# The last mixture-of-experts stage over gathered blocks of 128 tokens, edge counts summed in three parts, and a degree column added with its tile's sums

## The chip, the cores and the metric

The kernel runs on one core of one Trainium2 chip, as one launch. The metric is the device time of the core in microseconds (us); lower is better. The engines are named as in the profile: PE (matrix products, with PEld for its weight loads), DVE (vector), ACT (activation), POOL (gather and scatter transfers among others) and SP (issues most of the plain transfers).

## The reference

A graph of 3125 nodes with 256 features goes through four layers. Each layer adds a graph operation of the normalised x, and then a feed-forward operation of the normalised x. Two of these eight operations, and one detail of a third, matter here.

The last one, the feed-forward part of layer 3, is a mixture of 8 experts, of which each token uses the 2 with the highest router scores. The reference computes every expert for every token and multiplies by weights that are zero for six of the eight:

```python
logits = jnp.einsum('bsd,de->bse', xn, Wr) + br
top_vals, top_idx = jax.lax.top_k(logits, K)          # K = 2
w = jax.nn.softmax(top_vals, axis=-1)
w_full = jnp.einsum('bsk,bske->bse', w, jax.nn.one_hot(top_idx, E, dtype=w.dtype))
for e in range(E):                                    # E = 8, hidden width 512
    h = jax.nn.gelu(jnp.einsum('bsd,dh->bsh', xn, W1[e]) + b1[e], approximate=False)
    y_e = jnp.einsum('bsh,hd->bsd', h, W2[e]) + b2[e]
    y = y + y_e * w_full[..., e, None]
```

The graph part of layer 2 is the similarity stage: each edge (row, col) carries tanh(h[row] . h[col]), the messages are summed per row, and the sum is divided by the row's number of edges:

```python
alpha = jnp.tanh(jnp.sum(h[row] * h[col], axis=1))
out = jax.ops.segment_sum(h[col] * alpha[:, None], row, num_segments=num_nodes)
deg = jax.ops.segment_sum(jnp.ones_like(alpha), row, num_segments=num_nodes)
out = out / jnp.clip(deg, 1.0, None)[:, None]
return EPS * h + (1.0 - EPS) * out
```

The graph part of layer 0 is an attention over edges with a sum per destination node; the kernel counts each node's edges on the way (layer 1 needs that degree).

## The kernel before

All of x stays in SBUF as 25 tiles of 128 nodes (`R.x`, shown as `x_all` in the trace), beside its normalised form (`R.xn`, `xn_all`) and that form transposed (`R.xt`, `xt_all`). The kernel is a string of stages. Each opens its own buffers and semaphores (`Stage`), gives every engine its own instruction stream, and ends with a barrier of all engines, so no stage overlaps the next. Within a stage the order on each engine is the order of the code, and semaphores tie the engines together. Everything here is fp32.

**The last experts** (`experts`, called from `l3_ffn`, buffers `l3f_experts_*`). SP loads both weight sets of all 8 experts, 16 transfers of 512 KB (L545, L546), and the biases (L547, L549). PE waits for all of them. Then it walks over 25 tiles and, in each, over 8 experts. `hidden` makes the hidden values of one expert, transposed, with 8 matmuls of 128 columns (L573), weights as the stationary operand; ACT adds the bias and takes the gelu in four pieces of 128x128 (L622); 4 matmuls of 256 columns make the output (L588); DVE multiplies it by that expert's gate and adds it to x (L651). PE starts the next expert's `hidden` before the output of this one, with two PSUM banks for each. Once a tile it also turns the gates (L596) and multiplies them by the second biases (L600), which DVE adds (L664). After the last tile `store` writes x out.

**The similarity stage** (`similarity_gnn`, buffers `l2g_*`). For each of 25 column tiles jt, SP loads the counts of edges between all nodes and that tile, `cnt`, 1600 KB in two alternating slots (L1761). The 25 row tiles come in 7 groups q, six of 4 tiles and one of 1 (`JG`). For a group PE makes the dot products (`dot`, L1779, two matmuls of 128 columns per tile), ACT takes tanh (L1813), DVE multiplies by the counts (L1834), and PE adds the weighted rows up (`multiply_group`, L726, one matmul of 256 columns per tile). PE issues `dot` of group q+1 ahead of `multiply_group` of q. After the seventh group DVE sums the counts over all 25 row tiles in one reduction (L1839); PE turns these into the number of edges per node by a matmul with one column (L1793); DVE divides and adds to x (L1844 to L1850). PE waits for that last matmul (`out_ready`) before it frees the slot and goes on with the next tile.

**The edges of layer 0** (`hgt_edges`, buffers `l0g_edges_*`). 128 blocks of 512 edges, sorted by destination tile, run through a pipeline of gathers (L2776), one-hot matmuls and sums. `merge` adds a block's 261 columns of sums to the tile's: one column to `R.deg` (L2983) and 260 to `S.acc` (L2984).

**How fp32 matmuls read.** In the trace one fp32 matmul is two records, a transposition one.

## Time and profile before

| | |
|---|---|
| runs timed | 9985.02 us and 9925.31 us, median 9955.17 us |
| profiled execution | 9953.71 us, of which the traced span is 9951.7 us |
| instructions in the span | 152971 |
| mean granted PE clock | 0.787 of full speed |
| last DVE instruction of the last experts | starts at 9935.54 us |
| write-out of x issued | 9937.03 us and 9937.47 us |

The span is what the trace covers, from the first to the last instruction, and 2.0 us lie around it. The two timed runs differ by 0.6%. In a timeline row the first number is the start in us from the start of the span, the second the length; a bracket at the end gives the idle time before it and what ended it. "x16" means that so many records are merged into the row. In a row of stretches ("windows") each engine has its busy time and, in brackets, its records; then come the granted PE clock (1.00 is 2.4 GHz, 0.50 is 1.2 GHz), the share of the DMA engines in use, and GB/s.

### The profile page before, as it was taken

To read this page: it belongs to the slowest core of one execution; us is meant where nothing else is said; L and a number is where in the kernel's file an instruction comes from. 1 tells how busy PE (TensorE), PEld (TensorE's weight loads), DVE (VectorE), ACT (ScalarE), POOL (GpSimd) and SP (SyncE) were. 2 spreads that over 40 slices of the span, in tenths; PEclk is the share of its full clock that TensorE was granted. 3 is DMA by queue.
4 is the path that set the end of the run, shared out by engine and by line. 5 is a ranking of instruction groups with operands and counts; after the bars stand their busy time and mean duration, and the time that the engine had idled before them with its cause. 6 is when DMAs were issued, how large, how long until landed. Compare 5 with 4: busy or idle time off the path is not lost. (4 is left out here: it accounts for less than half of the span.)

```text
span 9951.7 us, 152971 instructions
## 1 busy us (share of the span) xinstructions
PE 8089.8 (81%) x39091; PEld 5788.6 (58%) x39092; DVE 5304.1 (53%) x13642; ACT 4303.5 (43%) x13895; POOL 3760.6 (38%) x3839
## 2 busy tenths in 40 slices
PE   4886888874566497778888979799979989995999
PEld 2333444444555375357776658666656656663998
DVE  4426777756777501213444651377757767775111
ACT  0025666631111022111115653487767867773333
POOL 3764333304666372000005530266545636651000
PEclk9997777787877698769885559877777877775999
DMA  1044444441111031002111120133433333332000
...
DMA packets 464761, 598.86 MB, mean 60 GB/s; under 512 B 250003, under 2 KB 369174, under 8 KB 454680
## 3 DMA queue, kind: packets, MB, share of 16 engines
...
## 5 line engine op out<-in xcount | busy, mean ns | idle before, releaser
L1436 POOL DMA_INDIRECT l3g_e_rows<-l3g_rows,l3g_e_records x1536 | 1487.6, 968 | 930.7 <-PE l3g_e_sums L1506 472.5
L1506 PE MATMUL l3g_e_sums<-l3g_e_rows,l3g_e_one_hot 128*128 128x260 f32 x3072 | 1157.2, 542 | 3.4 <-ACT l3g_e_rows L1554 2.5
L1583 DVE TENSOR_REDUCE l3g_e_block_max<-l3g_e_masked 128x2 f32<-128x1024 f32 x768 | 903.2, 1217 | 122.7 <-PE l3g_e_masked L1495 111.6
L1506 PEld LDWEIGHTS l3g_e_sums<-l3g_e_rows,l3g_e_one_hot 128*128 128x128 f32 x3072 | 777.2, 264 | 209.9 <-issue 21.5
L449 POOL DMA_INDIRECT edge_counts<-l0f_experts_total,l0f_experts_idx x416 | 642.4, 1544 | 411.0 <-issue 253.1
L1554 ACT ACTIVATE l3g_e_rows<-l3g_e_rows 128x64 f32<-128x64 f32 x3072 | 775.4, 335 | 12.5
L2776 POOL DMA_INDIRECT l0g_edges_rows<-hgt_rows,l0g_edges_records x512 | 485.2, 948 | 734.5 <-PE l0g_edges_sums L2828 605.2
L1454 PEld LDWEIGHTS l3g_e_spread<-l3g_dst_max,l3g_e_one_hot_turned 128*128 128x128 f32 x3072 | 424.9, 214 | 228.8 <-issue 228.4
L2887 ACT ACTIVATE l0g_edges_rows<-l0g_edges_rows 128x64 f32<-128x64 f32 x2048 | 514.4, 334 | 4.2
L1454 PE MATMUL l3g_e_spread<-l3g_dst_max,l3g_e_one_hot_turned 128*128 x3072 | 459.0, 276 | 41.1 <-ACT l3g_e_one_hot_turned L1559 22.6
L622 ACT ACTIVATE l0f_experts_hT<-l0f_experts_ph,l0f_experts_b 128x128 f32<-128x128 f32 x400 | 125.3, 364 | 815.2 <-PE l0f_experts_ph L573 815.2
L902 POOL DMA_INDIRECT edge_records<-se_records,se_positions x416 | 403.9, 971 | 167.5 <-issue 126.2
L460 PE MATMUL l0f_experts_pk<-ident,l0f_experts_key_wide 128*128 128x128 f32 x420 | 94.4, 365 | 456.8 <-DVE l0f_experts_key_wide L477 456.8
L1495 PE MATMUL l3g_e_masked<-l3g_e_codes_turned,row_codes 32*128 32x512 bf16 x1536 | 453.1, 419 | 0.0
L1531 ACT ACTIVATE xn_all<-xn_all,l3g_e_correction x1536 | 405.5, 337 | 71.1 <-issue 64.5
L1436 POOL DMA_INDIRECT l2f_e_rows<-l2f_rows,l2f_e_records x352 | 332.2, 944 | 268.9 <-PE l2f_e_sums L1506 165.4
L573 PE MATMUL l3f_experts_ph<-xt_all,l3f_experts_w 128*128 (+1 forms) x3200 | 394.9, 277 | 45.9 <-ACTq L616 45.9
L573 PEld LDWEIGHTS l3f_experts_ph<-xt_all,l3f_experts_w 128*128 128x128 f32 x3200 | 387.5, 193 | 64.8 <-ACTq L616 46.0
L622 ACT ACTIVATE l3f_experts_hT<-l3f_experts_ph,l3f_experts_b 128x128 f32<-128x128 f32 x800 | 228.7, 369 | 450.3 <-PE l3f_experts_ph L573 450.3
L651 DVE SCALAR_TENSOR_TENSOR x_all<-l3f_experts_py,gates,x_all 128x256 f32 x200 | 96.7, 484 | 608.9 <-PE l3f_experts_py L588 608.9
L488 DVE SCALAR_TENSOR_TENSOR l0f_experts_same<-l0f_experts_pk,l0f_experts_key,l0f_experts_earlier 128x512 f32<-128x512 f32 x416 | 310.4, 746 | 185.9 <-POOLq L454 185.9
L1834 DVE TENSOR_TENSOR l2g_weights<-l2g_tanh,l2g_cnt 128x512 f32<-128x512 f32 (+1 forms) x175 | 111.1, 635 | 526.6 <-ACT l2g_tanh L1813 424.6
...
## 6 DMA issues: line engine op xcount, KB each, us to landing
...
l0g_edges_rows<-hgt_rows,l0g_edges_records POOLq DMA_INDIRECT x512
```

The costliest lines, as they stand in the source:

```text
L449: self.nc.gpsimd.indirect_dma_start(out=self.table[:, :], in_=self.total[:, b, a:a + 1], in_offset=None, compute_op=ALU.add, out_offset=ba ...
L573: ins = nc.tensor.matmul(ph[:, e % 2, h * P:(h + 1) * P], w1s[:, e, c, h * P:(h + 1) * P], R.xt[:, c, ds(i * P, P)], start=(c == 0), stop= ...
L902: self.nc.gpsimd.indirect_dma_start(out=self.rec[:, :], in_=self.recs[:, c, :], in_offset=None, out_offset=bass.IndirectOffsetOnAxis(ap=se ...
L1436: nc.gpsimd.indirect_dma_start(out=Gt[:, k, a, 0:ROW_W], out_offset=None, in_=S.table[:, :], in_offset=bass.IndirectOffsetOnAxis(ap=recs[: ...
L1454: ins = nc.tensor.matmul(pd[:, a * 8:(a + 1) * 8], hotT[:, k % ROWS4, a * P:(a + 1) * P], S.dn[:, ds(t, 1), :].rearrange("p a c -> p (a c) ...
L1495: ins = nc.tensor.matmul(pu[:, h, :], R.codes[:, h, :], zt[:, k % 2, :], start=True, stop=True)
L1506: ins = nc.tensor.matmul(po[:, 0:HF1], hot[:, k % ROWS4, a], Gt[:, k, a, 0:HF1], start=(a == 0), stop=(a == CHUNKS - 1))
L1531: ins = nc.scalar.activation(a[:, h], a[:, h], ACT.Copy, scale=corr[:, k % ROWS4, h:h + 1])
L1554: ins = nc.scalar.activation(r, r, ACT.Copy, scale=Gt[:, k, a, h * (F + 1) + F:(h + 1) * (F + 1)])
L1583: nc.vector.tensor_reduce(tm[:, k % 2, 2 * half:2 * half + 2], pu[:, 2 * half:2 * half + 2, :], AX_X, ALU.max).then_inc(max_read, 1)
L2776: nc.gpsimd.indirect_dma_start(out=Gt[:, k, a, 0:HGT_W], out_offset=None, in_=S.table[:, :], in_offset=bass.IndirectOffsetOnAxis(ap=recs[: ...
L2887: ins = nc.scalar.activation(r, r, ACT.Copy, scale=rows_of(k)[:, a, h, F:F + 1])
```

## The change

**Last experts.** `sparse_experts` takes the place of `experts` in `l3_ffn` alone; the other two mixtures keep the old code. It computes for each token only its two experts.

- SP first writes `R.xn` to DRAM (`rows`), then loads the weights as before, and both biases repeated over all 128 partitions (into the space of `R.xt`), 2 MB and 1 MB. PE waits for all of it before the first block.
- DVE marks which experts a token uses; two matmuls with 200 columns count them ahead of each token; running sums, rounded up to 128 for each expert, give every choice a place in a list of NB = 56 blocks of 128 places (the highest number that can be needed, and always all 56 are computed). For the 50 pairs of tile and first or second choice DVE makes one-hot matrices and PE multiplies them (112 columns), which puts token number and gate at the places.
- For each block POOL gathers 128 rows from `rows`. PE turns them (2 transpositions), ACT keeps them; 2 matmuls of 512 columns with the tokens stationary make the hidden values; DVE adds the bias, ACT takes the gelu; PE turns the result (4), ACT keeps it; 4 matmuls of 256 columns make the output; DVE adds the second bias and multiplies by the gate; SP writes 128 rows to `results`. The steps of four blocks are interleaved on each engine. PE and DVE read the numbers of eight blocks' experts into registers at a time.
- When all blocks are stored, POOL gathers for each tile the results of the first and the second choice, 50 gathers of 128 rows, and DVE adds them to x.

**Similarity stage.** The reduction over 25 tiles becomes three over 8 tiles each, behind groups 1, 3 and 5 on DVE. The last tile is not reduced: PE now does four matmuls of one column instead of one, three on the partial sums and one on the last tile's counts themselves.

**Edges of layer 0.** Degree and sums become one buffer with 261 columns per tile, so that one addition takes the place of two; the degree is copied out at the end of the stage. `xn_all` grows by 100 bytes per partition, and what lies behind it in SBUF moves by 96 bytes.

```diff
+def expert_blocks(E):
+    return (2 * N + E * (P - 1)) // P
+
+
+def sparse_experts(nc, R, name, E, H, w1, b1, w2, b2):
+
...
+    NB = expert_blocks(E)
+    GR = 4
+    GA = 8
+    rows = nc.dram_tensor(name + "_rows", [NP, D], F32).ap()
+    results = nc.dram_tensor(name + "_results", [(NB + 1) * P, D], F32).ap()
...
+                sp.dma_start(rows.rearrange("(t p) d -> p t d", p=P), R.xn[:]).then_inc(stored, 16)
+                for e in range(E):
+                    sp.dma_start(w1s[:, e], w1[e].rearrange("(c p) h -> p c h", p=P)).then_inc(loaded, 16)
+                    sp.dma_start(w2s[:, e], w2[e].rearrange("(c p) d -> p c d", p=P)).then_inc(loaded, 16)
+                sp.dma_start(flat[:, 0:E * H], row(b1.rearrange("e h -> (e h)")).to_broadcast([P, E * H])
+                             ).then_inc(loaded, 16)
...
+                for b in range(NB):
+                    sp.wait_ge(scaled, b + 1)
+                    sp.dma_start(results[b * P:(b + 1) * P, :], yo[:, b % 4]).then_inc(y_stored[b % 4], 16)
...
+                pool.wait_ge(listed_all, 1)
+                for b in range(NB):
+                    if b >= GR:
+                        pool.wait_ge(turned, b - GR + 1)
+                    nc.gpsimd.indirect_dma_start(
+                        out=gx[:, b % GR], out_offset=None, in_=rows[:, :],
+                        in_offset=bass.IndirectOffsetOnAxis(ap=order[:, b:b + 1], axis=0)).then_inc(x_gathered[b % GR], 16)
+                for k in range(4):
+                    pool.wait_ge(y_stored[k], 16 * ((NB - 1 - k) // 4 + 1))
+                pool.wait_ge(none_stored, 16)
+                for j in range(2 * T):
+                    t, s = back(j)
+                    if j >= GA:
+                        pool.wait_ge(added, j - GA + 1)
+                    nc.gpsimd.indirect_dma_start(
+                        out=ga[:, j % GA], out_offset=None, in_=results[:, :],
+                        in_offset=bass.IndirectOffsetOnAxis(ap=at_i[:, s, t:t + 1], axis=0)).then_inc(returned[j % GA], 16)
...
+                for j in range(2 * T):
+                    pe.wait_ge(hot_made, j + 1)
+                    nc.tensor.matmul(pl[:, 0:2 * NB], hot_low[:, j % 4], hot_high[:, j % 4].rearrange("p a b -> p (a b)"),
+                                     start=(j == 0), stop=(j == 2 * T - 1)).then_inc(listed, 1)
+                pe.wait_ge(loaded, 16 * (2 * E + 2))
...
+                def turn(b):
+                    pe.wait_ge(x_gathered[b % GR], 16 * (b // GR + 1))
+                    if b >= 2:
+                        pe.wait_ge(x_kept, b - 1)
+                    for c in range(NC):
+                        ins = nc.tensor.transpose(pt[:, b % 2, c * P:(c + 1) * P], gx[:, b % GR, c * P:(c + 1) * P],
+                                                  R.ident[:])
+                    ins.then_inc(turned, 1)
+                def layer1(b):
+                    e = experts_of(pe, chosen, b)
+                    pe.wait_ge(x_kept, b + 1)
+                    if b >= 2:
+                        pe.wait_ge(biased, b - 1)
+                    for c in range(NC):
+                        ins = nc.tensor.matmul(ph[:, b % 2, 0:H], xT[:, b % 2, c],
+                                               w1s[:, e, c, :].rearrange("p a h -> p (a h)"),
+                                               start=(c == 0), stop=(c == NC - 1))
+                    ins.then_inc(hidden, 1)
...
+                def turn_hidden(b):
+                    pe.wait_ge(gelu, b + 1)
+                    if b >= 2:
+                        pe.wait_ge(h_kept, b - 1)
+                    for h in range(HC):
+                        ins = nc.tensor.transpose(pz[:, b % 2, h * P:(h + 1) * P], hb[:, b % 2, h * P:(h + 1) * P],
+                                                  R.ident[:])
+                    ins.then_inc(h_turned, 1)
+
+                def layer2(b):
+                    pe.wait_ge(h_kept, b + 1)
+                    if b >= 2:
+                        pe.wait_ge(scaled, b - 1)
+                    for h in range(HC):
+                        ins = nc.tensor.matmul(py[:, b % 2, 0:D], hT[:, b % 2, h * P:(h + 1) * P],
+                                               w2s[:, ds(chosen[b], 1), h, :].rearrange("p a d -> p (a d)"),
+                                               start=(h == 0), stop=(h == HC - 1))
+                    ins.then_inc(y_ready, 1)
...
+                for s in range(NB + 3):
+                    if s < NB:
+                        turn(s)
+                    if 0 <= s - 1 < NB:
+                        layer1(s - 1)
+                    if 0 <= s - 3 < NB:
+                        layer2(s - 3)
+                    if 0 <= s - 2 < NB:
+                        turn_hidden(s - 2)
...
+                def activate(b):
+                    act.wait_ge(biased, b + 1)
+                    nc.scalar.activation(hb[:, b % 2], hb[:, b % 2], ACT.Gelu).then_inc(gelu, 1)
+                def keep_hidden(b):
+                    act.wait_ge(h_turned, b + 1)
+                    if b >= 2:
+                        act.wait_ge(y_ready, b - 1)
+                    nc.scalar.activation(hT[:, b % 2], pz[:, b % 2, 0:H], ACT.Copy).then_inc(h_kept, 1)
+                for s in range(NB + 2):
+                    if s < NB:
+                        keep(s)
+                    if 0 <= s - 2:
+                        keep_hidden(s - 2)
+                    if 0 <= s - 1 < NB:
+                        activate(s - 1)
+
...
+                for j in range(2 * T):
+                    t, s = back(j)
+                    if j >= 4:
+                        dve.wait_ge(listed, j - 3)
+                    nc.vector.tensor_scalar(hot_low[:, j % 4], lane[:], low[:, s, t:t + 1], None, ALU.is_equal)
+                    nc.vector.tensor_scalar(hot_high[:, j % 4, 0], lane[:, 0:NB], high[:, s, t:t + 1], token[:, t:t + 1],
+                                            ALU.is_equal, ALU.mult)
+                    nc.vector.tensor_scalar(hot_high[:, j % 4, 1], lane[:, 0:NB], high[:, s, t:t + 1],
+                                            got[:, s, 1, t:t + 1], ALU.is_equal, ALU.mult).then_inc(hot_made, 1)
...
+                    dve.wait_ge(y_ready, b + 1)
+                    if b >= 4:
+                        dve.wait_ge(y_stored[b % 4], 16 * (b // 4))
+                    ch.link(nc.vector.tensor_tensor(yo[:, b % 4], py[:, b % 2, 0:D],
+                                                    b2s[:, ds(chosen[b], 1), :].rearrange("p a d -> p (a d)"), ALU.add))
+                    nc.vector.tensor_scalar(yo[:, b % 4], yo[:, b % 4], gate[:, b:b + 1], None, ALU.mult
+                                            ).then_inc(scaled, 1)
+                for s in range(NB + 3):
...
+                for j in range(2 * T):
+                    t, s = back(j)
+                    dve.wait_ge(returned[j % GA], 16 * (j // GA + 1))
+                    if s:
+                        dve.wait_ge(added, j)
+                    nc.vector.tensor_tensor(R.x[:, t], R.x[:, t], ga[:, j % GA], ALU.add).then_inc(added, 1)
...
-    experts(nc, R, "l3f_experts", 8, 2 * D, A["L3_ffn_W1"], A["L3_ffn_b1"], A["L3_ffn_W2"], A["L3_ffn_b2"], False)
+    sparse_experts(nc, R, "l3f_experts", 8, 2 * D, A["L3_ffn_W1"], A["L3_ffn_b1"], A["L3_ffn_W2"], A["L3_ffn_b2"])
...
-        counted = st.sb("counted", [P, 2, P])
+        counted = st.sb("counted", [P, 2, 3, P])
...
-                    pe.wait_ge(count_ready, jt + 1)
-                    nc.tensor.matmul(po[:, b, D:D + 1], counted[:, b], R.ones[:, 0:1], start=True, stop=True
+                    pe.wait_ge(count_ready, jt * 3 + 3)
+                    for n in range(3):
+                        nc.tensor.matmul(po[:, b, D:D + 1], counted[:, b, n], R.ones[:, 0:1], start=(n == 0), stop=False)
+                    nc.tensor.matmul(po[:, b, D:D + 1], cnt[:, b, T - 1], R.ones[:, 0:1], start=False, stop=True
                                      ).then_inc(out_ready, 1)
...
-                    nc.vector.tensor_reduce(counted[:, b], cnt[:, b].rearrange("p t n -> p n t"), AX_X, ALU.add
-                                            ).then_inc(count_ready, 1)
+                        if q % 2:
+                            nc.vector.tensor_reduce(counted[:, b, q // 2],
+                                                    cnt[:, b, JG[q - 1][0]:hi].rearrange("p t n -> p n t"), AX_X, ALU.add
+                                                    ).then_inc(count_ready, 1)
...
-                nc.vector.memset(R.deg[:], 0.0)
                 dve.wait_ge(copied, 3 * G)
-                ch.link(nc.vector.memset(S.acc[:], 0.0))
+                ch.link(nc.vector.memset(S.sums[:], 0.0))
...
-                    n = R.deg[:, ds(t, 1)]
-                    nc.vector.tensor_tensor(n, n, po[:, HF1:HF1 + 1], ALU.add)
-                    nc.vector.tensor_tensor(a, a, po[:, 0:HF1].rearrange("p (h f) -> p h f", h=HEADS), ALU.add
-                                            ).then_inc(merged, 1)
+                    s = S.sums[:, ds(t, 1)].rearrange("p a w -> p (a w)")
+                    nc.vector.tensor_tensor(s, s, po[:, 0:HF1 + 1], ALU.add).then_inc(merged, 1)
...
+                nc.vector.tensor_copy(R.deg[:], S.sums[:, :, HEADS * (DK + 1)])
...
-        R.hx = sb("xn_all", [P, T * HEADS * (D // HEADS + 1)])
+        R.hx = sb("xn_all", [P, T * (HEADS * (D // HEADS + 1) + 1)])```

PE in the last experts, before: two experts out of the loop over a tile's eight. `ph` are the hidden sums, `py` the outputs, `pg` the turned gates.

```order
L588 MATMUL l3f_experts_py<-l3f_experts_w,l3f_experts_hT 128x256 x4
L573 MATMUL l3f_experts_ph<-xt_all,l3f_experts_w 128x128 x8
L585 REGISTER_ALU
L588 MATMUL l3f_experts_py<-l3f_experts_w,l3f_experts_hT 128x256 x4
L594 REGISTER_ALU
L596 MATMUL l3f_experts_pg<-ident,l3f_experts_gates_tile 8x128
L573 MATMUL l3f_experts_ph<-xt_all,l3f_experts_w 128x128 x8
```

PE in the last experts after the change: one step of the loop over blocks, with the end of the step ahead of it. `turned` is the gathered block, `hidden_sums` the first layer of the block before it, `y` the output of the third block back, `hidden_turned` the gelu of the second.

```order
L853 MATMUL l3f_experts_hidden_turned<-ident,l3f_experts_hidden 128x128 x4
L833 MATMUL l3f_experts_turned<-ident,l3f_experts_gathered 128x128 x2
L843 ISA
L843 MATMUL l3f_experts_hidden_sums<-l3f_experts_w,l3f_experts_xT 128x512
L843 ISA
L843 MATMUL l3f_experts_hidden_sums<-l3f_experts_w,l3f_experts_xT 128x512
L862 REGISTER_ALU
L862 MATMUL l3f_experts_y<-l3f_experts_w,l3f_experts_hT 128x256
L862 ISA
L862 MATMUL l3f_experts_y<-l3f_experts_w,l3f_experts_hT 128x256
```

Two more matmuls of 256 columns close the step. The old pair of lines stands 200 times in an execution, this step 56 times.

DVE at the end of a tile of the similarity stage, before:

```order
L1834 TENSOR_TENSOR l2g_weights<-l2g_tanh,l2g_cnt 128x512
L1832 REGISTER_ALU
L1834 TENSOR_TENSOR l2g_weights<-l2g_tanh,l2g_cnt 128x128
L1839 TENSOR_REDUCE l2g_counted<-l2g_cnt 128x128
L1843 REGISTER_ALU
L1844 TENSOR_SCALAR l2g_deg<-l2g_po 128x1
```

The same place after the change:

```order
L2173 TENSOR_TENSOR l2g_weights<-l2g_tanh,l2g_cnt 128x512
L2179 TENSOR_REDUCE l2g_counted<-l2g_cnt 128x128
L2171 REGISTER_ALU
L2173 TENSOR_TENSOR l2g_weights<-l2g_tanh,l2g_cnt 128x128
L2184 REGISTER_ALU
L2185 TENSOR_SCALAR l2g_deg<-l2g_po 128x1
```

The last reduction has moved ahead of the last group's multiplication; two more like it stand further up. The size in these lines is that of the result, and the input of each is now 8 tiles instead of 25.

## Rows read from the trace of the kernel before

**Rows 1.** The page, part 1: busy time of each engine over the span

```profile
PE 8089.8 (81%) x39091; PEld 5788.6 (58%) x39092; DVE 5304.1 (53%) x13642; ACT 4303.5 (43%) x13895; POOL 3760.6 (38%) x3839
```

**Rows 2.** Windows: weight load, middle of last experts, similarity stage

```profile
9177.00:9206.00 29.00, 0.00 (x0) 0.00 (x0) 0.00 (x0) 0.00 (x0) 0.00 (x0) 0.50 0.94 290
9300.00:9600.00 300.00, 300.00 (x2016) 275.62 (x2016) 47.89 (x114) 107.75 (x342) 0.00 (x0) 1.00 0.00 0
4463.00:5210.00 747.00, 627.09 (x3798) 583.50 (x3798) 286.20 (x320) 97.85 (x176) 0.00 (x0) 0.90 0.21 55
```

**Rows 3.** Timeline: last experts, first load, first matmuls, an expert's period, the last addition

```profile
9177.91 0.39 SPq L545 DMA_DIRECT2D l3f_experts_w<-in_L_ffn_W_dram  x1
...
9206.47 6.73 PE L573 MATMUL l3f_experts_ph<-xt_all,l3f_experts_w 128*128 128x128 f32 x32 [45.90 <-ACTq L616]
...
9223.69 1.89 PE L588 MATMUL l3f_experts_py<-l3f_experts_w,l3f_experts_hT 128*128 128x256 f32 x8
9225.42 1.95 PE L573 MATMUL l3f_experts_ph<-xt_all,l3f_experts_w 128*128 x16
...
9935.54 0.42 DVE L664 TENSOR_TENSOR x_all<-x_all,l3f_experts_pb 128x256 f32 x1
```

**Rows 4.** Timeline: matmuls of 512 columns in a layer 0 projection, PE alone

```profile
494.69 15.61 PE L2466 MATMUL l0g_qp_pt<-l0g_qp_W,l0g_qp_xs 128*128 128x512 f32 x36
```

**Rows 5.** Timeline: transpositions (L718) between 256-column matmuls, layer 1 graph stage

```profile
3707.09 0.60 PE L718 MATMUL l1g_pt<-ident,l1g_cnt 128*128 128x128 f32 x4
...
3707.52 1.89 PE L726 MATMUL l1g_po<-xn_all,l1g_turned 128*128 128x256 f32 x8
...
3709.25 0.60 PE L718 MATMUL l1g_pt<-ident,l1g_cnt 128*128 128x128 f32 x4
...
3716.91 1.09 PE L718 MATMUL l1g_pt<-ident,l1g_cnt 128*128 128x128 f32 x8 [0.90 <-DVE x_all L853]
```

**Rows 6.** Timeline: small router matmuls at half clock, and a 200-wide operation in DVE's chain

```profile
9139.88 1.02 PE L291 MATMUL l3f_router_pt<-l3f_router_W,l3f_router_xs 128*128 128x8 f32 x4
...
9175.16 0.37 DVE L369 TENSOR_TENSOR l3f_gates_exp<-l3f_gates_exp,l3f_gates_rank 128x200 f32<-128x200 f32 x1
9175.57 0.36 DVE L370 TENSOR_REDUCE l3f_gates_total<-l3f_gates_exp 128x25 f32<-128x200 f32 x1
```

**Rows 7.** Timeline: a gather by POOL, layer 0 edges

```profile
1502.62 0.95 POOL L2776 DMA_INDIRECT l0g_edges_rows<-hgt_rows,l0g_edges_records  x1 [0.30 <-issue]
```

**Rows 8.** The page, part 6: indirect adds by POOL, last number us to landing

```profile
edge_counts<-l0f_experts_total,l0f_experts_idx POOLq DMA_INDIRECT x416, 2.9
```

**Rows 9.** Timeline: similarity stage, end of one tile to the end of the next

```profile
4700.75 5.53 DVE L1839 TENSOR_REDUCE l2g_counted<-l2g_cnt 128x128 f32<-128x3200 f32 x1
...
4706.33 0.38 PE L1793 MATMUL l2g_po<-ones,l2g_counted 128*128 128x1 f32 x2 [4.20 <-DVE l2g_counted L1839]
...
4707.12 5.40 PE L1779 MATMUL l2g_ps<-xt_all 128*128 x32 [0.40 <-PE l2g_po L1793]
...
4727.23 0.69 DVE L1834 TENSOR_TENSOR l2g_weights<-l2g_tanh,l2g_cnt 128x512 f32<-128x512 f32 x1 [2.82 <-ACT l2g_tanh L1813]
...
4728.58 2.32 PE L726 MATMUL l2g_po<-xn_all,l2g_weights 128*128 128x256 f32 x10
4728.78 0.28 ACT L1813 ACTIVATE l2g_tanh<-l2g_ps 128x128 f32<-128x128 f32 x1 [1.58 <-PE l2g_ps L1779]
...
4729.52 5.53 DVE L1839 TENSOR_REDUCE l2g_counted<-l2g_cnt 128x128 f32<-128x3200 f32 x1
```

**Rows 10.** Windows: similarity stage, the start of a tile and the rest of it

```profile
4706.00:4711.00 5.00, 4.27 (x22) 4.19 (x23) 1.94 (x6) 0.23 (x1) 0.00 (x0) 0.66 0.52 142
4711.00:4729.00 18.00, 18.00 (x124) 16.93 (x123) 4.15 (x6) 3.57 (x7) 0.00 (x0) 1.00 0.21 52
```

**Rows 11.** Timeline: layer 0 edges, the two additions of a block's sums

```profile
1501.71 0.15 DVE L2983 TENSOR_TENSOR deg<-deg,l0g_edges_sums 128x1 f32 x1 [0.21 <-DVE xn_all L2979]
...
1501.78 0.42 DVE L2984 TENSOR_TENSOR xn_all<-xn_all,l0g_edges_sums 128x260 f32 x1
```

198 lines of the change are left out of this document (197 added, 1 removed).

## The prediction

> **What bounds the kernel now.** I read the busy shares first, then the windows by stage, then the timeline of the three stages that the change touches. PE is busy for 81% of the span and everything else for less [rows 1], but stages do not overlap, so each has its own limit. In the last experts PE is busy without a gap, at full clock, while DVE and ACT work a sixth and a third of the time [rows 2]. This stage runs from its first load at 9177.9 us to the last addition, 9935.5 + 0.4: 758.1 us. Its first 28.6 us are the weight load, at 290 GB/s, in which no engine computes [rows 2, 3]. In the similarity stage PE is busy for 84% of the time at 0.90 of full clock [rows 2]. Here the timeline shows a wait that comes back 25 times: DVE sums the counts for 5.53 us, and PE stands for 4.20 us until it is done [rows 9]. The edges of layer 0 are short of DVE time in small pieces; only one of these is touched.
>
> **Last experts: matmul work.** An expert's period runs from 9223.69 to 9225.42 for the four 256-column matmuls (eight records), 1.73 us or 0.433 us each [rows 3]. I keep that price. Matmuls of 512 columns go by in 15.61 us for 36 records, so 0.43 us a record and 0.87 us a matmul [rows 4]. A transposition costs less: between one group of four and the next lie 2.16 us (3707.09 to 3709.25), 1.73 of them for eight 256-column records, which leaves 0.43 us for four, 0.11 us each [rows 5]. A step of the new loop has 6 transpositions, 2 wide matmuls and 4 of 256 columns: 0.66 + 1.73 + 1.73 = 4.12 us, and 56 steps are 231 us. The old loop spent 729 us on the same (9206.5 to 9935.5).
>
> The Trainium skill ("TensorE: Matmul & The Clock Gate", Part 4: PE-mode transpose) gives about 275 ns for such a transposition in a kernel's context. The length of a record agrees with that, but records overlap, and their spacing here is 0.11 us. By the page's figure a step would be 1.0 us longer and the total 55 us higher.
>
> Does anything stop PE in a step? Next to 4.12 us of PE stand, on ACT, a copy of 256 and a copy and a gelu of 512 columns (at most 2.8 us, since 128 columns take 0.28 [rows 9]), and on DVE 0.69 us for 512 columns [rows 9] and twice 0.42 for 256 [rows 3]. The tightest link: the turned hidden values leave PE at the end of a step, ACT copies them in at most 1.12 us, and PE needs them after the next step's two transpositions and two wide matmuls, 1.95 us later. So I take no stall per step, and put 0.5 us on each as the upper bound (28 us). The loop fills and drains for about 8 us, starts at half clock (the first 32 records took 6.73 us where 3.6 would do [rows 3], 3 us), and reads the experts' numbers into registers seven times, behind which PE's queue stands; no row shows that alone, so I bound it by 0 and 2 us and take 1 us each: 7 us. Loop: 231 + 18 = 249 us.
>
> **Last experts: before the loop.** SP now moves 3.3 MB of rows, 8.4 MB of weights and 3.1 MB of repeated biases, 14.8 MB; at 290 GB/s [rows 2] that is 51 us. Beside it the list is made. DVE's chain has some 60 small operations ahead of the one-hot part. One with 200 elements takes 0.41 us from start to start [rows 6], the tiny ones about half, together 18 us. Then 50 rounds: three DVE operations (about 0.45 us) and one PE matmul, which at half clock costs half of 1.02 us by the router's pair [rows 6]. With a ring of four, 50 x 0.5 = 25 us; if instead each round waited for the round trip, at most 1.5 us, 75 us. With 2 us of closing copies the list is ready after 45 us, under the load, so it costs nothing; without that cover (75 us) it ends at 95 and costs 44. The loop begins at 51 us. A gather takes POOL 0.95 + 0.30 us [rows 7] and is four blocks ahead, so it is hidden.
>
> **Last experts: after the loop.** This part is new and nothing covers it. The last store must land (2.5 us), then POOL issues 50 gathers at 1.25 us [rows 7], 62.5 us; the last lands about 3 us later (2.9 us is what the indirect adds show [rows 8]) with its addition of 0.4: 68 us. DVE's 50 additions of 0.4 us hide under the issue. Stage: 51 + 249 + 68 = 368 us against 758, so **390 us** less.
>
> **Similarity stage.** Three reductions of 8/25 of the elements take 1.77 us each. DVE has 2.82 us idle before each multiplication [rows 9], so the first two vanish in it. The third stands before the small multiplication of the seventh group: it starts at 4727.95 and ends at 4729.75 in the old times, tanh is ready at 4729.06, so that multiplication slips by 0.7 us, to 4730.1. PE starts the sixth group's rows at 4728.58 and needs 1.73 us, to 4730.3 [rows 9]; the slip is hidden. The 4.20 us of idleness go. In their place PE has four one-column matmuls, eight records with their weight loads at about 0.12 us, 1.0 us instead of 0.38. That is 3.6 us per tile. What is late next is PE itself.
>
> There is a second gain. After the wait the granted clock is 0.66 for 5 us, and 1.00 for the rest of the tile [rows 10]; the next 32 records take 5.40 us [rows 9], where at their later pace they take 3.6: 1.75 us. A gap of 0.90 us in the layer 1 stage leaves the clock up: the eight transpositions behind it take 1.09 us, the full-clock pace [rows 5]. The gap that remains here is 0.40 us, so I count the 1.75 too. A tile goes from 28.77 (4700.75 to 4729.52) to 23.4 us, and 25 tiles save **134 us**; without the clock, 90.
>
> **Edges of layer 0.** The column's addition and the next one start 0.07 us apart [rows 11], so dropping it saves 0.07 us in each of 128 blocks: **9 us** if DVE is the limit, 0 if not. The larger buffer costs one copy, under 1 us. The shift by 96 bytes of what lies behind I take as 0, between -10 and +20 us: nothing in the trace shows it.
>
> **Sum.** 390 + 134 + 9 = 533 us off the profiled execution's 9953.7 us gives 9420 us. That execution lies 1.5 us under the median of the two runs, so no correction is due.
>
> **Rivals.**
> - *The transfer of rows is slower than issue.* If the queue let the 50 last gathers through one after the other, each would take the 2.9 us to landing of [rows 8] instead of 1.25: 82 us more, 9502. For it: 128 scattered rows each. Against it: the edge gathers' steady 1.25 us [rows 7].
> - *The similarity stage keeps its slow starts.* The gap is shorter but PE still stops at each tile's end: 25 x 1.75 = 44 us, 9464.
> - *PE runs the new loop at half clock or waits in every step.* Twice 4.12 us adds 231 us: 9650. For it: seven different waits in a step. Against: the slack above, and the full-clock pace in the layer 1 stage, which also waits for ACT between groups [rows 5].
> - *Slower than before: blocks pass one at a time.* If the rings don't overlap (one semaphore waits for the whole chain of a block), a block costs gather 1.25 + 2.9, PE 4.1, ACT 2.2, DVE 1.5 and ten handovers of 0.15, 13.5 us, and with PE idle between, half clock adds 4.1: 17.6 us. That is 13.5 more on 56 blocks, 756 us, total 10176. It decides from a step of 13.6 us on, where the 533 us are used up. Against it: each ring has two or four slots and the order of the code lets three blocks stand between.
> - *The change does not shorten the matmul work.* Not possible from the code: always 56 blocks.
>
> **How the numbers follow.** Chances: forecast 0.74, slow starts kept 0.10, slower transfers or list 0.08, half clock or waits in each step 0.06, one block at a time 0.02. The range takes in the bounds that can add up in the likely cases: 28 us of stalls, 44 us of clock, part of the list and the tail above, and below the free register loads, a tail under its issue estimate and faster loads, some 35 us: 9385 to 9540. Faster by over 2% (about what a measurement of this kernel can tell from no change, under 9756 us) holds in all cases but the last and the far end of the half-clock case: 0.96; within 2%: 0.02; slower: 0.02.
>
> **What would show it.** Right: the last experts take about 370 us, with a loop of 4.1 us per block and PE without gaps; a tail of some 65 us in which only POOL and DVE work; tiles of the similarity stage 23.4 us apart with a clock of 1.00. Wrong: gaps on PE before L843 or L862, a loop start later than 55 us after the stage's first load, gathers in the tail more than 1.3 us apart, or a granted clock below 0.9 in either place.

## The result, and the profile after

The changed kernel took 9362.1 and 9401.1 us, median 9381.6 us, against 9955.2 us before: ratio 0.9424 [0.9276, 0.9572]. On another chip, with more executions of both, its median was 9401.9 us against 9985.2 us, ratio 0.9396 [0.9358, 0.9433]. The forecast of 9420 us had the direction right, and its range began at 9385 us, 3.4 us above the measured median. By its own measure, the profiled execution, the change took 552.6 us off (9953.7 to 9401.1), where the sum said 533; by the medians it took 573.6 us off on the first chip and 583.4 on the second.

Where it went, in the two profiled executions. The edges run from their first sum to the division behind them, the similarity stage from its first load of counts to the first transposition of the next layer norm:

| stretch | before, us | after, us | saved | predicted |
|---|---|---|---|---|
| edges of layer 0 | 1242.4 | 1223.9 | 18.5 | 9 |
| similarity stage | 764.3 | 612.9 | 151.4 | 134 |
| last experts, first load to last addition | 758.1 | 356.4 | 401.7 | 390 |
| end of last experts to the write-out | 1.1 | 7.3 | -6.2 | 0 |
| all else | | | -13 | 0 |

Nearly all of the last row is two long stages that no part of the change touches: 6.4 us from the first hidden matmul of layer 0's experts to the first counts of layer 1 (1178.1 to 1184.5) and 7.6 us in the graph stage of layer 3 (2625.0 to 2632.6).

**Last experts.** Windows of the kernel after (engine busy us with records, clock, DMA share, GB/s): the load, the rest of the list, the loop, the returns.

```profile
9021.00:9063.00 42.00, 26.98 (x84) 21.15 (x84) 40.30 (x192) 0.00 (x0) 0.63 (x3) 0.50 1.02 355
9063.00:9071.00 8.00, 6.53 (x21) 5.01 (x20) 7.50 (x34) 0.00 (x0) 0.00 (x0) 0.50 0.03 9
9085.00:9305.00 220.00, 219.24 (x964) 154.58 (x963) 78.69 (x161) 74.39 (x160) 45.37 (x48) 1.00 0.21 62
9312.00:9377.00 65.00, 0.00 (x0) 0.00 (x0) 20.85 (x49) 0.00 (x0) 47.27 (x50) 0.52 0.35 101
```

They answer to [rows 2]. The loop has PE without a gap at full clock, as the old stage had. The first two lines hold a surprise: the load is over after 42 us at 355 GB/s, and for 8 us more only DVE and PE work. That is the list. Timeline of the kernel after, one round of the list on DVE, and the first gather:

```profile
9037.57 0.28 DVE L969 TENSOR_SCALAR l3f_experts_hot_low<-l3f_experts_lane,l3f_experts_low 128x128 f32<-128x128 f32 x1
...
9037.77 0.31 DVE L970 TENSOR_SCALAR l3f_experts_hot_high<-l3f_experts_lane,l3f_experts_high,l3f_experts_token 128x56 f32<-128x56 f32 x1
9037.99 0.31 DVE L972 TENSOR_SCALAR l3f_experts_hot_high<-l3f_experts_lane,l3f_experts_high,l3f_experts_got 128x56 f32<-128x56 f32 x1
...
9038.21 0.28 DVE L969 TENSOR_SCALAR l3f_experts_hot_low<-l3f_experts_lane,l3f_experts_low 128x128 f32<-128x128 f32 x1
...
9071.49 1.01 POOL L801 DMA_INDIRECT l3f_experts_gathered<-l3f_experts_rows,l3f_experts_order  x1 [49.77 <-DVEq L982]
```

A round takes 0.64 us (9037.57 to 9038.21) on DVE alone, 32 us in all, and the gather waits for DVE's list, not for a DMA. Timeline of the kernel after, one step of the loop on PE, ACT and DVE:

```profile
9083.69 1.89 PE L862 MATMUL l3f_experts_y<-l3f_experts_w,l3f_experts_hT 128*128 x8
...
9085.42 0.60 PE L853 MATMUL 3f_experts_hidden_turned<-ident,l3f_experts_hidden 128*128 128x128 f32 x4
9085.85 0.38 PE L833 MATMUL l3f_experts_turned<-ident,l3f_experts_gathered 128*128 128x128 f32 x2
9086.05 0.60 ACT L894 ACTIVATE l3f_experts_hT<-3f_experts_hidden_turned 128x512 f32<-128x512 f32 x1 [2.71 <-PE 3f_experts_hidden_turned L853]
9086.07 1.88 PE L843 MATMUL l3f_experts_hidden_sums<-l3f_experts_w,l3f_experts_xT 128*128 x4
...
9087.79 1.89 PE L862 MATMUL l3f_experts_y<-l3f_experts_w,l3f_experts_hT 128*128 x8
9088.10 0.69 DVE L991 TENSOR_TENSOR l3f_experts_hidden<-l3f_experts_hidden_sums,xt_all 128x512 f32<-128x512 f32 x1 [1.54 <-PE l3f_experts_hidden_sums L843]
```

From L862 to L862 are 4.10 us: 1.73, then 0.43 for four transpositions, 0.22 for two (9085.85 to 9086.07), then 1.72. No row of PE has a bracket, so nothing waits, and 52 of the 55 distances from one L862 to the next in the stage are 4.10 us (the last three, where the loop drains, are shorter). Timeline of the kernel after, the end:

```profile
9309.65 0.35 DVE L1000 TENSOR_SCALAR l3f_experts_result<-l3f_experts_result,l3f_experts_gate 128x256 f32<-128x256 f32 x1
...
9312.57 0.94 POOL L811 DMA_INDIRECT l3f_experts_returned<-l3f_experts_results,l3f_experts_at_i  x1 [32.38 <-DMA l3f_experts_results<-l3f_experts_result]
9313.82 0.95 POOL L811 DMA_INDIRECT l3f_experts_returned<-l3f_experts_results,l3f_experts_at_i  x1 [0.30 <-issue]
...
9373.83 0.95 POOL L811 DMA_INDIRECT l3f_experts_returned<-l3f_experts_results,l3f_experts_at_i  x1 [0.30 <-issue]
...
9377.02 0.43 DVE L1012 TENSOR_TENSOR x_all<-x_all,l3f_experts_returned 128x256 f32<-128x256 f32 x1 [0.53 <-DMA l3f_experts_returned<-l3f_experts_results,l3f_experts_at_i]
9384.70 0.39 SPq L150 DMA_DIRECT2D out_dram<-x_all  x1
```

The gathers follow each other by 1.25 us, as the edge gathers in [rows 7]. Behind the last addition 7.25 us pass until x is written out; in the kernel before it was 1.1.

**Similarity stage.** Tile view of the kernel after for the sums of counts (durations ns least/median/most, first and last start):

```profile
L2131 PE MATMUL l2g_po<-ones,l2g_counted x150: 167/250/250, 4483.1 to 5050.8; 128*128 128x1 f32 x150
L2179 DVE TENSOR_REDUCE l2g_counted<-l2g_cnt x75: 1894/1927/1941, 4462.9 to 5047.6; 128x128 f32<-128x1024 f32 x75
```

The same view of the kernel before:

```profile
L1839 DVE TENSOR_REDUCE l2g_counted<-l2g_cnt x25: 5524/5529/5532, 4492.4 to 5207.4; 128x128 f32<-128x3200 f32 x25
```

First and last start over 24 tiles give the mean tile: (5050.8 - 4483.1) / 24 = 23.65 us after, (5207.4 - 4492.4) / 24 = 29.79 us before. The one tile of [rows 9] had 28.77, and it was not typical. In the kernel before, the tiles go round in fours, of about 28.8, 30.0, 30.2 and 30.5 us. The wait is 4.2 us in each; what differs is the first 32 records behind it, with 5.4, 6.1, 6.6 and 6.8 us. [rows 9] had caught the shortest of the four. Timeline of the kernel after, the end of a tile:

```profile
4716.61 1.93 DVE L2179 TENSOR_REDUCE l2g_counted<-l2g_cnt 128x128 f32<-128x1024 f32 x1
...
4717.11 2.37 PE L1063 MATMUL l2g_po<-xn_all,l2g_weights 128*128 128x256 f32 x10
...
4718.45 0.28 DVE L2173 TENSOR_TENSOR l2g_weights<-l2g_tanh,l2g_cnt 128x128 f32<-128x128 f32 x1
4719.32 0.72 PE L2131 MATMUL l2g_po<-ones,l2g_counted 128*128 128x1 f32 x6
4719.91 0.36 PE L2132 MATMUL l2g_po<-ones,l2g_cnt 128*128 128x1 f32 x2
...
4721.06 3.83 PE L2116 MATMUL l2g_ps<-xt_all 128*128 x32 [0.79 <-PE l2g_po L2132]
```

The 4.20 us of waiting of [rows 9] are gone, and the first 32 records take 3.83 us in every tile, where they took 5.4 to 6.8, 6.1 in the mean.

### The profile page after: what moved, and what is told of

Read it like the earlier page. It is cut to its first block and busy times, and to the rows that moved or that the text cites. A ratio compares the mean times of both kernels' runs of the same rounds, so it can differ in the third digit from the quotient of the medians.

```text
span 9399.4 us, 144274 instructions
## 1 busy us (share of the span) xinstructions
PE 7570.3 (81%) x35478; PEld 5260.6 (56%) x35479; DVE 5338.3 (57%) x13731; ACT 4119.1 (44%) x13239; POOL 3868.1 (41%) x3948
## 5 line engine op out<-in xcount | busy, mean ns | idle before, releaser
L1843 PE MATMUL l3g_e_sums<-l3g_e_rows,l3g_e_one_hot 128*128 128x260 f32 x3072 | 1162.0, 544 | 3.0 <-DVE xn_all L1955 3.0
L1843 PEld LDWEIGHTS l3g_e_sums<-l3g_e_rows,l3g_e_one_hot 128*128 128x128 f32 x3072 | 781.2, 266 | 212.0 <-issue 22.2
L1832 PE MATMUL l3g_e_masked<-l3g_e_codes_turned,row_codes 32*128 32x512 bf16 x1536 | 450.6, 417 | 0.0
L3168 PE MATMUL l0g_edges_sums<-l0g_edges_rows,l0g_edges_one_hot 128*128 128x261 f32 x1024 | 365.7, 517 | 1.1 <-ACT l0g_edges_rows L3227 1.1
L460 PEld LDWEIGHTS l0f_experts_pk<-ident,l0f_experts_key_wide 128*128 128x128 f32 x420 | 59.3, 177 | 515.4 <-DVE l0f_experts_key_wide L477 515.3
L1876 ACT ACTIVATE l3g_e_codes_turned<-l3g_e_turns 32x512 bf16<-32x512 bf16 x384 | 223.2, 581 | 267.1 <-PE l3g_e_turns L1804 266.2
L1896 ACT ACTIVATE l3g_e_one_hot_turned<-l3g_e_turns,ones 128x512 f32<-128x512 f32 x384 | 260.6, 679 | 172.9 <-PE l3g_e_turns L1824 172.1
L3301 DVE TENSOR_REDUCE l0g_edges_block_max<-l0g_edges_masked 128x2 f32<-128x1024 f32 x256 | 312.2, 1220 | 31.6 <-PE l0g_edges_masked L3197 28.2
```

The lines of the kernel that those rows point to most:

```text
L1832: ins = nc.tensor.matmul(pu[:, h, :], R.codes[:, h, :], zt[:, k % 2, :], start=True, stop=True)
L1843: ins = nc.tensor.matmul(po[:, 0:HF1], hot[:, k % ROWS4, a], Gt[:, k, a, 0:HF1], start=(a == 0), stop=(a == CHUNKS - 1))
L3168: ins = nc.tensor.matmul(po[:, 0:HF1 + 1], hot[:, k % RING, a], Gt[:, k, a, D:ONE + 1], start=(a == 0), stop=(a == CHUNKS - 1))
```

## The experiments

**Each part alone.** The diff of the change was applied in its three parts, and once only its enlarged buffer, with nothing using it:

```diff
-        R.hx = sb("xn_all", [P, T * HEADS * (D // HEADS + 1)])
+        R.hx = sb("xn_all", [P, T * (HEADS * (D // HEADS + 1) + 1)])
```

> The last experts' change alone. Theory (the parts are independent): the last stage lasts 363 us instead of 759, every other stage is as in the kernel before, so the time falls by about 396 us to 9560. Rival (the sparse stage also gains from, or changes, something outside it, such as placement of buffers or DRAM): another stage moves by more than 5 us, and the total differs from minus 396 by as much.

> The count sums in three parts alone. Theory: the similarity stage (first tile's counts to the next layer norm) goes from 764 to 613 us, so minus 151 us, about 9804. Rival (part of that came from the shift of buffers by 96 bytes): less than 140 us in that stage.

> The merged degree column alone. The changed kernel's edge stage of layer 0 was 18.7 us shorter, where I had forecast 9. Theory (an addition with its address computing holds DVE up for 0.15 us, 128 times): minus 19 us in the edge stage here. Rival 1 (execution spread): minus 9 here. Rival 2 (the 96-byte shift does it): minus 19 here and as much in the layout-only kernel.

> The kernel before with xn_all larger by 25 words and nothing else changed, so that what lies behind it moves by 96 bytes. Theory: no stage moves by more than 3 us, total within 0.3% of the kernel before. Rival: the edge stage is 10 to 19 us shorter, or the first experts stage is 7 us longer, as in the changed kernel.

| kernel | us | ratio to before (9985.4) | edges of layer 0 | similarity | layer 3 router to write-out |
|---|---|---|---|---|---|
| before, first chip | | | 1242.4 | 764.3 | 815.0 |
| last experts alone | 9607.3 | 0.9621 [0.9599, 0.9642] | 1256.7 | 763.3 | 420.5 |
| counts alone | 9845.3 | 0.9862 [0.9834, 0.9889] | 1252.8 | 611.4 | 815.1 |
| degree alone | 9927.6 | 0.9946 [0.9928, 0.9965] | 1194.8 | 764.5 | 814.6 |
| layout alone | 9984.8 | 1.0000 [0.9985, 1.0016] | 1254.9 | 764.0 | 815.0 |

Each part's gain stands in its own stage, and the shift of buffers is worth nothing in time. The other stages are not as still as the expectations had them. The kernel with the new layout alone has 12.5 us more in the edges than the kernel before, and 9.8 more in the experts of layer 0; but kernels with the old layout have that too (1252.8 us in the edges with the counts alone, 1187.3 in those experts), so the one profiled execution of the kernel before was short in both, and the rival has nothing left.

The last experts alone saved 394.5 us in their own stretch and 378 in the kernel (357 to 400 by the interval), where 396 was expected. One stage goes the other way. From its first sums to the layer norm behind it, the graph stage of layer 3 took 2632.6 to 2654.4 us (mean 2644) in the five profiled executions with the new code in the last experts and not in layer 2's, and 2600.0 to 2634.7 (mean 2618) in the fourteen without it. The clock granted in it is 0.75 in the five and 0.75 or 0.76 in the fourteen. No experiment looked for the cause; in the kernel with everything together it took 2614.5.

The surprise is the third part: the merged column has a stage 60 us shorter than the new layout alone, and it took 35 to 72 us off the kernel by the interval, where the kernel with all three parts had shown 18.5 and the prediction said 9.

**The changed kernel again.** No edit.

> The changed kernel again, in more executions, beside the kernel before on one chip. Theory 1 (what the single parts showed adds up): 378 + 140 + 58 = 576 us less, ratio 0.942, and the edge stage of layer 0 goes by in 1195 us in the executions at 0.79 of full clock there. Theory 2 (the parts of the prediction): 9420 is right on average and the first result was a good draw: ratio 0.946 or above.

The medians stand at 0.9416 and the interval excludes 0.946. Its profiled execution had 1210.1 us in the edges, at a clock of 0.75 (900 to 1960 us): the theory's 1195 belongs to 0.79, so that was not met in this execution. Its runs spread from 9355.5 to 9414.3 us.

**What the wait in the similarity stage costs.** The kernel before, with work for PE in the wait:

```diff
+                    for d in range(9):
+                        nc.tensor.matmul(po[:, b, D + 2:2 * D], R.xn[:, 0, 0:P], R.xn[:, 1, 0:D - 2], start=True, stop=True)
                     pe.wait_ge(count_ready, jt + 1)
```

> The kernel before, with nine matmuls of 254 columns into unused columns of po while PE waits for the counts at the end of each tile (3.9 us of work in a wait of 4.2 us). Theory (the wait costs twice, once as idleness and once by the clock behind it): clock 1.00 throughout, tiles of 28.0 us instead of 29.8, the stage 45 us shorter though PE does more. Rival (only the idleness costs): tiles of 29.8 us or more, and the whole 151 us of the change come from the wait itself.

The stage went from 764.3 to 709.4 us, 54.9 less with more work. This is one execution, but the stage repeats well: every kernel with the one reduction and no filling had it in 762.9 to 764.5 us. Timeline of this kernel, the end of a tile, and its next first records:

```profile
4520.74 2.32 PE L726 MATMUL l2g_po<-xn_all,l2g_weights 128*128 128x256 f32 x10
4522.90 4.02 PE L1793 MATMUL l2g_po<-xn_all 128*128 128x254 f32 x18
4527.38 0.38 PE L1795 MATMUL l2g_po<-ones,l2g_counted 128*128 128x1 f32 x2 [0.46 <-DVE l2g_counted L1841]
4528.29 3.83 PE L1779 MATMUL l2g_ps<-xt_all 128*128 x32 [0.52 <-PE l2g_po L1795]
```

The wait is 0.46 us now, PE's last multiplication still waits for the same DVE reduction (5.64 us here, 5.53 before), and the records behind it take 3.83 us in every tile. The granted clock is 0.98 (4480 to 5200 us), where it was 0.90. So the theory holds: of the 151 us, 55 are the clock that the wait took away (2.2 us a tile), and the other 96 the wait itself.

**Placement or size of the reductions.** The kernel before with all three reductions at the old place, and the changed kernel with them one group earlier. The edit of the second:

```diff
-                        if q % 2:
+                        if q in (0, 2, 4):
                             nc.vector.tensor_reduce(counted[:, b, q // 2],
-                                                    cnt[:, b, JG[q - 1][0]:hi].rearrange("p t n -> p n t"), AX_X, ALU.add
+                                                    cnt[:, b, 4 * q:4 * q + 8].rearrange("p t n -> p n t"), AX_X, ALU.add
```

> The kernel before with the three count reductions and the four one-column matmuls of the change, but all three reductions behind the seventh group, where the one stood. Theory (the gain is the placement, under DVE's idle time): PE waits 4.2 us or more per tile as before, and the stage lasts 765 to 785 us. Rival (shorter reductions are cheaper in themselves): below 755 us.

> The changed kernel with the reductions one group earlier, behind groups 0, 2 and 4, so that none stands before the short seventh group's multiplication. Theory (the third reduction of 1.93 us still holds PE up for 0.2 us per tile): the similarity stage lasts 603 to 609 us instead of 613. Rival (PE's work alone sets it): 612 to 614.

Behind the last group, the stage lasted 788.8 us, 24.5 more than with one reduction: splitting costs, only the placement pays. That is above the theory's upper end of 785 us. The three reductions take 3 x 1.86 us, hardly more than the one, and PE waits 4.1 us as before; the 1.0 us a tile is more likely the added one-column matmuls, which run at a low clock (their records take 0.35 us there, 0.25 in the changed kernel). No run takes that apart. One group earlier the stage lasted 611.7 us against 612.9: the rival holds, PE's work sets the tile, and no gain is left in the reductions.

**What starts the loop of the last experts.** The changed kernel with five tiles to a DVE operation:

```diff
+                for k in range(2 * G):
...
+                    nc.vector.tensor_tensor(same[:, b], lane[:, 0:NB].unsqueeze(1).to_broadcast([P, U, NB]),
+                                            spread(high[:, a, c:c + U], NB), ALU.is_equal).then_inc(ch.sem, 1)
+                    nc.vector.tensor_tensor(hot_low[:, b], lane[:, :].unsqueeze(1).to_broadcast([P, U, P]),
+                                            spread(low[:, a, c:c + U], P), ALU.is_equal)
+                    dve.wait_ge(ch.sem, ch.base + ch.n)
+                    nc.vector.tensor_tensor(hot_high[:, b, :, 0], same[:, b], spread(token[:, c:c + U], NB), ALU.mult)
+                    nc.vector.tensor_tensor(hot_high[:, b, :, 1], same[:, b], spread(got[:, a, 1, c:c + U], NB), ALU.mult
+                                            ).then_inc(hot_made, 1)
```

> The changed kernel with the one-hot matrices made for five tiles at a time, 40 DVE operations instead of 150. Theory (the list ends last, the load 8 us before it): the 50 rounds take 20 us instead of 32, the first block starts 45 to 47 us after the stage's first transfer instead of 53.5, and the stage lasts 355 us instead of 363. Rival (the load ends last, as the prediction has it): 362 to 364.

Timeline of this kernel, the first gather and the first transposition (its first transfer is at 9026.7):

```profile
9064.86 1.01 POOL L802 DMA_INDIRECT l3f_experts_gathered<-l3f_experts_rows,l3f_experts_order  x1 [37.51 <-DVEq L992]
...
9071.01 1.11 PE L836 MATMUL l3f_experts_turned<-ident,l3f_experts_gathered 128*128 128x128 f32 x4 [7.54 <-DMA xt_all<-in_L_ffn_b_dram]
```

The list is ready 12 us earlier, the loop starts at 44.3 us instead of 53.4, and router to write-out takes 409.5 us instead of 419.4. Now PE names the last load (the second bias) and waits 7.5 us for it: the list had ended last, and the load does now. This decides against the prediction's claim that the load covers the list.

**The edges of layer 0.** Is it PE's clock, the number of DVE instructions, or something else? First the kernel before with six filling matmuls a block, then with the degree added twice:

```diff
                     if half == 0:
+                        for _ in range(6):
+                            nc.tensor.matmul(pd[:, 256:256 + P], R.ident[:], R.ident[:], start=True, stop=True)
+                    if half == 0:
                         pe.wait_ge(scores_kept, i + 2)
```

```diff
                     nc.vector.tensor_tensor(n, n, po[:, HF1:HF1 + 1], ALU.add)
+                    m = spare[:, ds(t, 1)]
+                    nc.vector.tensor_tensor(m, m, po[:, HF1:HF1 + 1], ALU.add)
```

> The kernel before, with six matmuls of 128 columns per block into unused columns while PE waits for the block's maxima in the edges of layer 0 (a wait of 1.2 to 1.7 us per block). Theory (the stage goes by PE's granted clock, which changes between 0.64 and 0.81 from one stretch of 100 us to the next, and one DVE instruction less only tips it): clock above 0.9, stage of 1100 to 1190 us instead of 1243 to 1257. Rival (DVE's instructions bound the stage, 0.15 to 0.45 us for the one removed): the stage stays at 1243 to 1257 us or grows by up to 1.3 us a block, 170 us.

> The kernel before, with a second addition of the degree column, to another column, in each of the 128 blocks of layer 0. Theory (clock): the stage changes by something between 0 and plus 60 us, not in proportion to 128 times the instruction's 0.15 us, and the granted clock moves with it. Rival 1 (start spacing): plus 9 us. Rival 2 (an instruction costs the 0.45 us a block that the single part saved): plus 58 us at the same clock.

The filled kernel had the clock at 0.96 and the stage at 1140.2 us, 113 below the mean of 1253.6 us that six kernels with the separate addition and nothing filled in show (1242.4 to 1259.0). The second addition gave 1276.9 us, 23 more than that mean, at an unchanged clock of 0.72, and 1.0020 [1.0004, 1.0035] in time, 4 to 35 us. That rules out 58. It does not rule out the 9 by itself, but the stage is 18 us above the longest of the six, and the clock theory wanted the clock to move.

Then the waits of DVE showed a difference that neither theory had. Waits of DVE, 900 to 1900 us (us in total, times, longest) in which the profile shows nothing that DVE waited for; the layout-only kernel, which has the separate addition:

```profile
DVE l0g_edges_block_max L2961 <- issue: 42.1, 24, 3.7
DVE l0g_edges_exponents L2956 <- issue: 12.4, 10, 1.2
```

The same of the degree-only kernel:

```profile
DVE l0g_edges_block_max L2960 <- issue: 3.8, 12, 0.3
```

Timeline of the layout-only kernel, DVE, where one of these pieces stands:

```profile
1149.76 0.18 DVE L2931 COPY l0g_edges_rows<-l0g_edges_records 128x64 bf16<-128x64 bf16 x1 [0.22 <-DVE l0g_top L2972]
1153.11 1.23 DVE L2961 TENSOR_REDUCE l0g_edges_block_max<-l0g_edges_masked 128x2 f32<-128x1024 f32 x1 [3.17 <-issue]
1155.57 0.17 DVE L2956 TENSOR_TENSOR l0g_edges_exponents<-l0g_edges_scores,l0g_edges_spread 128x16 f32<-128x16 f32 x1 [1.23 <-issue]
```

DVE stands 3.17 and 1.23 us without a releaser, and again 80 us later: once in each turn of its loop, which has 8 blocks. These idle pieces stand in every kernel so far with the separate addition, and in none of the six executions with the merged column. Four kernels took length, place and addition apart. Into the merged version went one or two memsets per block, of one element in each partition, or 16 memsets ahead of the loop; and in the kernel before the addition got a fixed address, which leaves out the degrees per tile. The edits of the last two:

```diff
+                for c in range(16):
+                    nc.vector.memset(spare[:, c:c + 1], 0.0)
```

```diff
-                    n = R.deg[:, ds(t, 1)]
+                    n = R.deg[:, 0:1]
```

> The merged column, with two one-element memsets per block added on DVE, so that the loop's body again has the 292 instructions of the kernel before. Theory (the body's length brings the idle pieces): they come back, 3.2 and 1.2 us per turn, 60 us in 14 turns, and the stage lasts 1240 to 1270 us. Rival (the addition or its place brought them): none, stage 1195 to 1230 us (1195 to 1224 measured, and at most 15 us for the memsets).

> The merged column with one one-element memset per block, 284 instructions in the loop's body. Theory (length): the idle pieces are there or not as in degree_still, which has the same length and the addition; if the limit lies between 276 and 284, the stage is above 1235 us, if between 284 and 292, below 1225. Rival (the addition): none here, and pieces in degree_still.

> The merged column with 16 memsets of one column ahead of the loop, so that the loop keeps 276 instructions and lies 16 instructions further on. Theory (length): no idle pieces, stage 1195 to 1225 us. Rival (position): the pieces come back, stage 1240 us or more.

> The kernel before with the separate addition always to column 0 (the degrees per tile are left out), which drops the instruction that works out its address: 284 in the loop's body. Theory (length): as merged_plus1. Rival (the addition itself): idle pieces of 3.2 and 1.2 us per turn and a stage of 1240 to 1260 us, while merged_plus1 has none.

| kernel | records of DVE in a turn | the loop begins | pieces on DVE, medians | clock | stage, us |
|---|---|---|---|---|---|
| degree alone | 306 | | none | 0.79 | 1194.8 |
| shifted | 306 | 16 later | 3.6 + 1.2 | 0.77 | 1205.5 |
| one memset | 314 | 7 later | 3.6 + 1.2 | 0.72 | 1250.3 |
| fixed address | 314 | 8 later | 3.5 + 1.2 | 0.72 | 1247.2 |
| two memsets | 322 | 14 later | 3.3 + 1.2 | 0.73 | 1228.3 |
| layout alone | 322 | 15 later | 3.2 + 1.2 | 0.73 | 1254.9 |

A turn is counted in records of the trace, with those that wait or compute an address; the expectations leave 30 of them out and speak of 276, 284 and 292. Where the loop begins is counted in DVE's instructions against the first row: seven blocks stand ahead of the loop, so an instruction more in a block moves it by seven, and the separate addition needs one memset more. Two memsets per block bring the pieces back, but so does a shift at the short length, waits of the shifted kernel:

```profile
DVE l0g_edges_block_max L2963 <- issue: 42.9, 12, 4.2
DVE l0g_edges_exponents L2958 <- issue: 14.8, 12, 1.2
```

So my theory of the loop's length fell: place brings them as well, and the addition isn't needed.

What DVE stands for shows in another row of the same traces, the DMA queue that loads instructions. Queues of the layout-only kernel, of the degree-only kernel and of the shifted one, 900 to 1900 us (packets, MB, share):

```profile
q14 instruction: 63, 0.52, 0.2%
```

```profile
q14 instruction: 4, 0.03, 0.0%
```

```profile
q14 instruction: 64, 0.52, 0.2%
```

Where the pieces are, five packets of 8 KB more come in every turn; two of them fall in the 7 us of the rows above. It holds for all kernels here: over the whole execution this queue has 161 to 170 packets in the thirteen with the pieces and 96 to 111 in the six without (seven executions). The shifted kernel differs from the degree-only one in DVE's program alone. So where the loop begins 7 instructions later, or up to the 30 of the kernel with the degree added twice, code is loaded again in every turn, and DVE stands meanwhile. The queue is not named for an engine, so that these packets are what DVE waits for is read from the counts and not shown packet by packet.

The shifted kernel kept nearly all of the gain (1205.5 us, where 1240 or more was expected with the pieces), and the kernel with two memsets (1228.3) was shorter than the one with one (1250.3). With the clock moving between 0.72 and 0.79 the shares can't be read. The last two runs held the clock up: the merged column with the six filling matmuls, without and with the 16 memsets.

> The merged column with six filling matmuls per block, nothing else. All theories: as in t4_all, clock 0.96 to 0.97, no idle pieces of over 1 us on DVE, the stage in 1082 us (1077 to 1090).

> The same with 16 memsets of one column ahead of the loop, which bring the idle pieces back. Theory (with the clock held, DVE is the limit, and the pieces are the whole gain of the merged column): 1135 to 1145 us, as s3_edges_fill with the addition. Rival 1 (the addition is the whole gain, the pieces are hidden): 1080 to 1090 us. Rival 2 (both): between, 1100 to 1130, which gives each share.

Windows, 900 to 1900 us, of the filled kernel with the separate addition, then of the merged and of the shifted one:

```profile
900.00:1900.00 1000.00, 840.57 (x5849) 591.76 (x5847) 801.78 (x1986) 713.17 (x2425) 416.16 (x441) 0.96 0.46 120
```

```profile
900.00:1900.00 1000.00, 870.26 (x6158) 616.45 (x6159) 833.31 (x1976) 750.64 (x2556) 430.60 (x456) 0.97 0.48 123
```

```profile
900.00:1900.00 1000.00, 850.07 (x5969) 601.86 (x5967) 810.80 (x1915) 726.84 (x2473) 426.51 (x451) 0.96 0.48 123
```

The stages took 1140.2, 1086.8 and 1114.3 us. At an even clock the addition, with the instruction that finds its address, costs 25.9 us (1140.2 - 1114.3, 0.20 us a block), and the pieces 27.5 us (1114.3 - 1086.8, of some 60 us that they last). Each is the difference of two single executions; the kernel with everything together, whose edge stage is that of 1086.8 us, had 1082.1, so they hold to some 5 us. Rival 2 holds: both.

**Everything that paid.** The changed kernel with early reductions, the batched list, the filling matmuls, and `sparse_experts` also in layer 2:

```diff
-    experts(nc, R, "l2f_experts", E, 2 * D, A["L2_ffn_W1"], A["L2_ffn_b1"], A["L2_ffn_W2"], A["L2_ffn_b2"], False)
+    sparse_experts(nc, R, "l2f_experts", E, 2 * D, A["L2_ffn_W1"], A["L2_ffn_b1"], A["L2_ffn_W2"], A["L2_ffn_b2"])
```

> The changed kernel with everything that paid put together: early reductions, batched one-hot matrices, six filling matmuls per block in the edges of layer 0, and the sparse experts for the mixture of layer 2 too (4 experts, 52 blocks). Theory: edges of layer 0 in 1100 to 1150 us (1195 to 1224 in the changed kernel), layer 2's experts in 340 us instead of 393, the similarity stage 5 and the last experts 8 us less; together 120 to 150 us below the changed kernel, 9250 to 9290. Rival (without the extra addition the edge stage is bound by DVE and the filling work is in the way): edges at 1195 us or above, total 9320 or above.

It took 9181.4 us, ratio 0.9185 [0.9166, 0.9204] to the kernel before: 220 us below the changed kernel's 9401.9, where 120 to 150 were expected. Its edge stage took 1082.1 us (113 to 142 us less), where 1100 to 1150 was expected. Layer 2's experts took 331.5 us from the first transfer to the next stage's first instruction, 393.9 before; the last experts are 10 us shorter.

## Why the prediction came out as it did

- **What held.** The direction, the large terms and the mechanisms of the matmul work, the return and the similarity stage. The sum of 533 us was 19.6 us short on the profiled execution (552.6) and 40 to 50 short by the medians (573.6 and 583.4).
- **The steps that failed: the prices of two small terms, and the range's lower end.** The edges were put at 9 us and are worth some 50 in the mean, the similarity stage at 134 and gave 151; the last experts gave 12 us more than their 390. "A tail under its issue estimate and faster loads, some 35 us" was the whole room below, with nothing for these terms coming out larger and nothing for the spread between executions, though the two runs before differed by 60 us. The median of 9381.6 us needs the 19.6 us above, and 19.5 us more by which it lies below the profiled execution. That second half was the draw of two executions: the four of the second chip had a median of 9401.9 us, inside the range, though only because the kernel before was 30 us slower there too.
- **Similarity stage, 134 us: the term "a tile goes from 28.77" was mis-sized.** One tile stood for 25, and it was the shortest of a round of four. The mean was 29.79, so 25 x 1.0 us were missing; the tile after, 23.65, was predicted as 23.4. The clock's part, counted at 1.75 us, was 2.2 in the filled kernel, and the first 32 records say the same (6.1 in the mean against 3.83). The reductions take 1.93 us, not 1.77, and nothing hangs on it.
- **Edges of layer 0, 9 us: mis-sized by five.** "The column's addition and the next one start 0.07 us apart" took the distance of two starts for the price. An addition with the instruction that finds its address costs 0.20 us a block at an even clock, 26 us. And the loop's idle pieces went, with the reloading of its code, of which I had read no row: 27.5 us more. Over five executions with the merged column (1194.7 to 1223.9) and six without, the means differ by 49 us. The two contributions can be told apart only with the clock held; how they add up while it moves between 0.72 and 0.79 stays open.
- **Last experts, loop: price of a step right, the additions too high.** 4.10 us a step for 4.12, no stall in any. Filling, the slow start and the seven register loads were put on top with 18 us and took some 6: the loop lasted 235 us (9074.5 to 9309.7), not 249. No step shows a register load. This is most of what the last experts gave beyond their 390 us. By the Trainium skill's 275 ns for a transposition ("TensorE: Matmul & The Clock Gate", Part 4) a step would be 5.1 us, an estimate from the page's figure; the trace disagrees with it as a price, 0.11 us from one to the next, while the records' length (0.27) agrees.
- **Last experts, before the loop: right number, wrong reason.** The load was said to end last at 51 us with the list under it at 45. The load took 42 us, at 355 GB/s. The 290 of the old one was the mean of a window with its start and end in it: from 9180 to 9201 us it ran at 364, from 9202 to 9206 at 51. The list took 50.4, as a round took 0.64 us of DVE and not 0.5, and the loop began at 53.4 us. Two errors cancelled, and that is luck; the batched list showed it.
- **Tail: 68 us predicted; 67.8 measured** (9309.65 to 9377.45), bound by POOL's issue. The 6 us behind it were not foreseen.
- **Rivals.** Slow transfers of rows, slow starts kept, half clock and one block at a time all failed to appear, by the rows above.
